# Layer norm, projection and second attention of a two-layer transformer in one block instead of three

### What is the reference?

```python
def _layernorm(x, axis=-1, eps=1e-05):
    m = jnp.mean(x, axis=axis, keepdims=True)
    v = jnp.var(x, axis=axis, keepdims=True)
    return (x - m) / jnp.sqrt(v + eps)
...
        scores = jnp.einsum('bhnd,bhmd->bhnm', q, k) * SCALE
        attn = jax.nn.softmax(scores, axis=-1)
        out = jnp.einsum('bhnm,bhmd->bhnd', attn, v)
        out = out.transpose(0, 2, 1, 3).reshape(B, N, C)
        return out @ Wo.T + bo
```

### Which lines change?

The three blocks become one. The norm of each batch, its projection of queries and keys and its split are written into the lists of the attention block, with two buffers of parts instead of one and of norm tiles by turns. `xT` is read directly (no copy of a batch), and its row of ones is the one that earlier norms wrote. Batch 0's parts are stored first; SyncE, not GpSimd, then loads batch 0's keys and the first nine loads of queries, and only behind these stores batches 1 to 3. TensorE projects values of batch 0 ahead of the first search and those of batches 1 to 3 between its matmuls. GpSimd takes over zeroing, the selector and its two writes into the key buffers. `value_wide` is two tiles, zeroed apart.

The diff, cut to its core:

```diff
-            @block.sync
-            def _(sp):
-                for n, (w, c) in {"q": (wqk, 0), "k": (wqk, DIM), "v": (wv, 0), "o": (wo, 0)}.items():
-                    sp.dma_start(w[0:DIM, c:c + DIM], io[f"L1_attn_W{n}T"]).then_inc(w_in, 16)
-                    sp.dma_start(w[DIM:AUG, c:c + DIM], io[f"L1_attn_b{n}"].unsqueeze(0)).then_inc(w_in, 16)
-                with sp.Fori(0, BATCH) as b:
-                    sp.wait_ge(step, (b + 1) * PROJ_STEPS)
-                    for i in range(PARTS):
-                        sp.dma_start(qD[bass.ds(b * TILES, TILES), i].rearrange("t p c -> p t c"),
-                                     parts[0:DIM, i, :].rearrange("p (t c) -> p t c", t=TILES)).then_inc(q_st, 16)
-                    sp.dma_start(kD[bass.ds(b, 1)].rearrange("a i p n -> (a p) i n"), parts[DIM:128, :, :]).then_inc(k_st, 16)
-                sp.wait_ge(q_st, BATCH * PARTS * 16)
-                sp.wait_ge(k_st, BATCH * 16)
...
-            @block.scalar
-            def _(act):
-                nc.scalar.activation(identb[:, :], ident[:, :], ACT.Copy).then_inc(init, 1)
-                act.wait_ge(sel_done, PARTS + 1)
-                for k in range(2):
-                    nc.scalar.activation(keys[k][MROW:128, :, :], bc_free(sel[MROW:128, :], 128 - MROW, PAD),
-                                         ACT.Copy).then_inc(init, 1)
...
-            @block.vector
-            def _(dve):
-                nc.vector.memset(V[:, :, :, MHD:MHD + 1], 1.0).then_inc(init, 1)
-                nc.vector.memset(oT[DIM:AUG, :], 1.0).then_inc(init, 1)
-                dve.wait_ge(w_in, 16 * 8)
-                nc.vector.tensor_scalar(wqk[:, 0:DIM], wqk[:, 0:DIM], MHD ** -0.5, None, ALU.mult).then_inc(scaled, 1)
-                nc.vector.memset(mparts[:, :], 0.0).then_inc(init, 1)
-                for k in range(QBUFS):
-                    nc.vector.memset(qs[k][64:128, :, :], 0.0).then_inc(init, 1)
-                for k in range(2):
-                    nc.vector.memset(keys[k][64:96, :, :], 0.0).then_inc(init, 1)
...
-        Vw = o.sb("value_wide", [TP, 2, TILES, MH, VSTEP])
+        Vw = [o.sb("value_wide0", [TP, TILES, MH, VSTEP])]
...
+            pool.wait_ge(e_own, 4)
+            nc.gpsimd.memset(keys[0][64:96, :, :], 0.0).then_inc(pinit, 1)
+            for k in range(QBUFS):
+                pool.wait_ge(pinit, k + 1)
+                nc.gpsimd.memset(qs[k][64:128, :, :], 0.0).then_inc(pinit, 1)
+            pool.wait_ge(pinit, QBUFS + 1)
+            nc.gpsimd.memset(mparts[:, :], 0.0).then_inc(pinit, 1)
+            pool.wait_ge(pinit, QBUFS + 2)
+            nc.gpsimd.memset(sel[:, :], 0.0).then_inc(sel_done, 1)
+            for i in range(PARTS):
+                pool.wait_ge(sel_done, i + 1)
+                nc.gpsimd.affine_select(out=sel[:, :], in_=sel[:, :], compare_op=ALU.not_equal, fill=1.0,
+                                        base=-(MROW + MH * i), pattern=[[-1, MH]], channel_multiplier=1).then_inc(sel_done, 1)
+            pool.wait_ge(sel_done, PARTS + 1)
+
+            def set_selector(k):
+                nc.gpsimd.tensor_copy(keys[k][MROW:128, :, :], bc_free(sel[MROW:128, :], 128 - MROW, PAD)).then_inc(sel_set, 1)
+
+            nc.gpsimd.memset(Vw[0][:, :, :, :], 0.0).then_inc(zeroed, 1)
+            pool.wait_ge(zeroed, 1)
+            set_selector(0)
+            pool.wait_ge(sel_set, 1)
+            nc.gpsimd.memset(keys[1][64:96, :, :], 0.0).then_inc(pinit, 1)
+            pool.wait_ge(pinit, PINIT)
+            set_selector(1)
+            pool.wait_ge(sel_set, 2)
...
+                pool.wait_ge(v_cp, 2 * b + 2)
+                if b == 1:
+                    pool.wait_ge(v_cp, 2 * BATCH)
+                    pool.wait_ge(q_st[BATCH - 1], 16 * PARTS)
+                    pool.wait_ge(k_st[BATCH - 1], 16)
+                    pool.wait_ge(v_wide, 1)
+                    nc.gpsimd.memset(Vw[1][:, :, :, :], 0.0).then_inc(zeroed, 1)
+                if b > 0:
+                    pool.wait_ge(k_st[b], 16)
+                    pool.wait_ge(pinit, PINIT)
+                    for i in range(PARTS):
+                        nc.gpsimd.dma_start(keys[b % 2][i * 24:(i + 1) * 24, :, :],
+                                            kD[b].rearrange("j (d h) n -> (j d) h n", h=MH)).then_inc(k_in[b % 2], 16)
+                pool.wait_ge(zeroed, min(b, 1) + 1)
+                pool.wait_ge(w_set, 2)
+                nc.gpsimd.tensor_copy(Vw[b % 2][:, :, :, 0:MHD + 1], V[:, b * TILES:(b + 1) * TILES, :, :]).then_inc(v_wide, 1)
...
+            def store_parts(b):
+                sp.wait_ge(pstep, (b + 1) * PROJ_STEPS)
+                sp.dma_start(kD[b].rearrange("i p n -> p i n"), parts[DIM:128, b % 2, :, :]).then_inc(k_st[b], 16)
+                for i in range(PARTS):
+                    sp.dma_start(qD[b * TILES:(b + 1) * TILES, i].rearrange("t p c -> p t c"),
+                                 parts[0:DIM, b % 2, i, :].rearrange("p (t c) -> p t c", t=TILES)).then_inc(q_st[b], 16)
+
+            store_parts(0)
+            sp.wait_ge(pinit, 1 + QBUFS)
+            sp.wait_ge(k_st[0], 16)
+            for i in range(PARTS):
+                sp.dma_start(keys[0][i * 24:(i + 1) * 24, :, :],
+                             kD[0].rearrange("j (d h) n -> (j d) h n", h=MH)).then_inc(k_first, 16)
+            sp.wait_ge(q_st[0], 16 * PARTS)
             for u in range(QBUFS):
                 load(u)
+            for b in range(1, BATCH):
+                store_parts(b)
+            for b in range(1, BATCH):
+                sp.wait_ge(q_st[b], 16 * PARTS)
             for u in range(QBUFS, UNITS):
                 sp.wait_ge(scored, (u - QBUFS + 1) * XT)
                 load(u)
...
+            for b in range(BATCH):
+                turn_normed(b)
+                if b == 0:
+                    pe.wait_ge(w_in, 16 * 8)
+                    pe.wait_ge(scaled, 1)
+                project_qk(b)
+            for t in range(TILES):
+                last = project_v(0, t)
+            last.then_inc(v_mm, 1)
+            pe.wait_ge(x_cp, BATCH)
+            pe.wait_ge(k_first, 16 * PARTS)
             pe.wait_ge(q_in[0], 16 * PARTS)
             for n in range(AN):
                 search(0, 0, n)
+                b, t = divmod(n, TILES)
+                last = project_v(b + 1, t)
+                if t == TILES - 1:
+                    last.then_inc(v_mm, 1)
+            for t in range(AN - 2 * TILES, TILES):
+                last = project_v(3, t)
+            last.then_inc(v_mm, 1)
+            pe.wait_ge(v_cp, BATCH * 2)
+            pe.wait_ge(identb_set, 1)
             turn_maxima(0)
+            pe.wait_ge(qk_cp, BATCH * 2)
+            pe.wait_ge(sel_set, 1)
+            pe.wait_ge(pinit, 1 + QBUFS)
...
+            def split_qk(b):
+                dve.wait_ge(qk_cp, b * 2 + 2)
+                if b >= 2:
+                    dve.wait_ge(q_st[b - 2], 16 * PARTS)
+                    dve.wait_ge(k_st[b - 2], 16)
+                to = parts[:, b % 2, :, :]
+                pt = Steps(dve, pstep, b * PROJ_STEPS)
+                pt.link(nc.vector.tensor_copy(to[:, 0, :], qk[:, :]))
+                pt.link(nc.vector.tensor_tensor(rest[:, :], qk[:, :], to[:, 0, :], ALU.subtract))
+                pt.link(nc.vector.tensor_copy(to[:, 1, :], rest[:, :]))
+                pt.link(nc.vector.tensor_tensor(to[:, 2, :], rest[:, :], to[:, 1, :], ALU.subtract))
+                assert pt.n == PROJ_STEPS
+
+            centre(0)
+            centre(1)
+            spread(0)
+            scale(0)
+            spread(1)
+            dve.wait_ge(w_in, 16 * 8)
+            nc.vector.tensor_scalar(wqk[:, 0:DIM], wqk[:, 0:DIM], MHD ** -0.5, None, ALU.mult).then_inc(scaled, 1)
+            centre(2)
+            scale(1)
+            nc.vector.memset(V[:, :, :, MHD:MHD + 1], 1.0).then_inc(w_set, 1)
+            nc.vector.memset(oT[DIM:AUG, :], 1.0).then_inc(w_set, 1)
+            spread(2)
+            centre(3)
+            scale(2)
+            split_qk(0)
+            spread(3)
+            scale(3)
+            for b in range(1, BATCH):
+                split_qk(b)
             for n in range(AN):
                 maxima(0, n)
+            dve.wait_ge(pinit, 2 + QBUFS)
             split_maxima(0)
 
...
 def heads_layer(nc, io, H, xT, ident, edge):
-    norm_stage(nc, "norm_mha", H, xT, ident)
     heads_stage(nc, io, H, xT, ident, edge)
```

187 lines of the change are left out of this document (114 added, 73 removed).

### What did one profiled run look like?

How to read it: one execution, slowest core, us unless ns; L and a number is a source line. 1 busy time by engine, 2 the same in 40 slices (tenths; PEclk the granted TensorE clock), 3 DMA queues, 4 the chain that set the end, 5 groups by cost and what they waited for, 6 DMA issues and landing times. The chain is left out here.

```text
span 5434.7 us, 70881 instructions
## 1 busy us (share of the span) xinstructions
PE 4514.4 (83%) x24566; PEld 2740.3 (50%) x24566; DVE 3523.1 (65%) x8760; ACT 2183.2 (40%) x3715; POOL 937.3 (17%) x1106
## 2 busy tenths in 40 slices
PE   7797899999999999999998899999489999961004
PEld 3463344444444444444554555555379899861002
DVE  7546677777777776777654677777455555774325
ACT  1352344444444444444443445444334444320001
POOL 0122111111111111111000000000033320005771
PEclk9555899999999999999999899999589999985556
DMA  2004354666454546564553401110110010000110
GB/s 69 8 1 100 98 139 126 144 118 144 119 139 117 136 119 131 120 136 119 136 135 105 120 25 36 34 26 1 24 25 15 7 20 6 7 2 7 20 14 12
DMA packets 324643, 389.21 MB, mean 72 GB/s; under 512 B 119857, under 2 KB 274749, under 8 KB 323492
## 3 DMA queue, kind: packets, MB, share of 16 engines
q1 hardware_dynamic: 233848, 185.45, 17.0%
q0 software_dynamic: 58368, 172.46, 10.4%
q10 hardware_dynamic: 32076, 26.80, 2.7%
HBM read 313.90 MB, written 70.64 MB: 71 GB/s over the span
## 5 line engine op out<-in xcount | busy, mean ns | idle before, releaser
L1072 PE MATMUL mem_kv<-mem_weights,mem_table 128*128 128x456 f32 x4608 | 1955.7, 546 | 0.0
L1340 DVE SCALAR_TENSOR_TENSOR mem_weights<-mem_above,mem_exps 128x912 f32<-128x912 f32 x1152 | 1272.7, 1105 | 685.5 <-ACT mem_exps L1217 682.5
L1217 ACT ACTIVATE mem_exps<-mem_above 128x912 f32<-128x912 f32 x1152 | 1069.7, 929 | 931.5 <-PE mem_above L1059 931.3
L1072 PEld LDWEIGHTS mem_kv<-mem_weights,mem_table 128*128 128x128 f32 x4608 | 871.5, 189 | 566.9 <-issue 451.0
L1059 PE MATMUL mem_above<-mem_operands,mem_selector 123*128 123x456 bf16 x2304 | 636.6, 357 | 57.8 <-DMA mem_inv_z<-scratch_inv_z 32.5
L2195 DVE TENSOR_REDUCE mha_chunk_max<-mha_max_scores 114x1 f32<-114x342 f32 x864 | 438.5, 513 | 326.4 <-PE mha_max_scores L2063 311.6
L2086 PE MATMUL mha_sums<-mha_probs,mha_value_wide 114*72 114x114 f32 (+1 forms) x5184 | 607.2, 261 | 14.2 <-ACT mha_probs L2177 14.2
L2086 PEld LDWEIGHTS mha_sums<-mha_probs,mha_value_wide 114*72 114x72 f32 (+1 forms) x5184 | 559.4, 143 | 23.3 <-issue 21.3
L1059 PEld LDWEIGHTS mem_above<-mem_operands,mem_selector 123*128 123x128 bf16 x2304 | 218.2, 98 | 574.9 <-issue 462.6
L2177 ACT ACTIVATE mha_probs<-mha_scores 114x912 f32<-114x912 f32 x324 | 297.5, 930 | 377.8 <-PE mha_scores L2075 377.8
L960 POOL DMA_DIRECT2D mem_table<-in_L_ffn_tables_dram x288 | 153.3, 538 | 1365.0 <-PE mem_kv L1072 1359.7
(11 more groups left out here) (591 smaller groups left out, 5257.6 us busy)
## 6 DMA issues: line engine op xcount, KB each, us to landing
mem_table<-in_L_ffn_tables_dram POOLq DMA_DIRECT2D x288, 512.0 KB, 6.0
mem_operands<-scratch_second_scores SPq DMA_DIRECT2D x216, 256.5 KB
mem_operands<-scratch_first_scores SPq DMA_DIRECT2D x288, 128.2 KB
mem_inv_z<-scratch_inv_z SPq DMA_DIRECT2D x72, 228.0 KB
scratch_second_scores<-mem_sel_parts ACTq DMA_DIRECT2D x81, 171.0 KB
scratch_first_scores<-mem_sel_parts ACTq DMA_DIRECT2D x108, 114.0 KB
...
```

The source lines that it names most:

```text
L1072: last = nc.tensor.matmul(acc[k][:, 0:SPAN], table[:, k, ch, :], W[:, J % 3, c, :], start=(ch == 0), stop=(ch == CHUNKS - 1))
L1217: nc.scalar.activation(E[:, J % 2, :, :], psD[J % 2][:, :, 0:SPAN], ACT.Exp).then_inc(exped, 1)
L1340: nc.vector.scalar_tensor_tensor(W[:, J % 3, :, :], psD[J % 2][:, :, 0:SPAN], 0.0, E[:, J % 2, :, :], ALU.is_ge, ALU.mult).then_inc(weight ...
```

### How long did it take before?

| what | us |
|---|---|
| median of 3 runs | 5440.1 |
| lowest, highest | 5429.24, 5451.2 |
| profiled execution, its own time | 5436.34 |
| span of that execution (first to last instruction) | 5434.7 |

### Did it help?

The edit saved 0.56% of the run time.

The changed kernel took 5411.9 us (median of five runs, four of them between 5407.5 and 5418.7), the kernel before 5439.6 in the same comparison: a ratio of 0.9944, 95% interval 0.9932 to 0.9957. The fifth run took 7819.3 us at a granted clock of 0.56, where the others have 0.88, and is not in the ratio. The forecast was 5415.3. What the traces show of the gain is where the prediction put it, in the stretch from the norm's first VectorE instruction to the first scores.

A forecast was written before the change was run, and what follows sets the result against it. Bound: the second attention's start, 123.1 us of mutual waits before the first scores. Split at 46.3, first maximum 74.3, scores 98.3: 24.8 us less, from median 5440.1 to 5415.3 us; range 5390 to 5429.

The forecast's parts named there:

- The port: In the norm, VectorE's tensor_scalars pass GpSimd only between two of its instructions; batch 0's split ends at 46.3 us.
- the list's end: GpSimd's zeroing, value_wide and selector work at the attention's start keeps it busy until 39.1 us after the norm's start.
- the value 0 of that bound: Two-input VectorE operations wait 0 behind a GpSimd memset; otherwise up to a whole memset, moving the chain 4.2 us at most.
- hand-over lost: Rival, chance 0.17: the weights' scaling misses GpSimd's gap in the norm; split ends at 50.8 us, time 5419.8 us.
- Cheap zeroing: Rival, chance 0.10: GpSimd writes bf16 zeros in pairs, 7 us fall out of its list, time 5408 us.
- Port not held: Rival, chance 0.12: VectorE does not wait for GpSimd in the norm; split ends at 22.6 us, time 5391.6 us.
- The term of the stores: Early round trip: a batch's stores land 8.3 us after its split, plus 0.5 for key loads; batch 1's 8.3 again.
- The first search: From first maximum to first scores, with value projections between search matmuls: 24.0 us, against 15.8 before; scores at 98.3 us.
- The loop has the same instructions in the same order: The main loop behind the first scores is unchanged, so the run gets shorter by what the first scores move.
- The clock: Rival, chance 0.06: float32 projections in the search leave the loop at the low clock level; 5473 us.

The follow-up runs named there:

- the three runs: Changed kernel with GpSimd's later list behind the fourth split (5403.5 us), its bf16 work in 32-bit words (5396.6 us), or one more value_wide zeroing (time not used).

### Why was the prediction right?

**The port.** Each step held: memsets at 0.844 ns an element (6.93 us for 8208 bf16), casts of 7.0 where 7.5 was taken, the list's end at 37.9 against 39.1; eight tensor_scalars in the order that was worked through, two in one gap, none of the two-input operations held behind a memset (0.76 us at 3863.44), so the value 0 of that bound was right and "hand-over lost" fell. "Cheap zeroing" fell with the 6.93. "Port not held" fell with the three runs: with the list ahead of the split ending 26 us sooner, 15 sooner or 5.6 later, the split moved by -15.7 (there the first zeroing and the norm's own chain are the bound), -13.8 and +5.6. The Trainium skill (SBUF — State Buffer, Who interferes with whom) says that tensor_scalar and cast can take the port pair that VectorE shares with GpSimd and then wait for a whole GpSimd instruction, and that a reduction never does. The trace agrees: 6.79, 6.99 and 7.03 us for the first, 4.69 for a cast of eight numbers in the run with the projections spread, and a reduction of 0.74 us beside a memset.

**The term of the stores was too small.** From a split's end to its stores' landing 8.3 us were taken from the kernel before, plus 0.5; it took 10.8 the first time, and 10.8 again from the issue of batch 1's stores. The old row had no loads beside its stores; the run without early loads shows 8.6, runs with them 9.7 to 11.2. From the split to the first maximum that makes 32.4 us instead of 28.0, 1.9 more at the first landing and 2.5 at the second; as the split was 1.8 early, the first maximum is 2.6 late.

**The first search was too long.** 24.0 us were summed from TensorE's matmuls, 0.475 and 0.40 us each. By these prices a search matmul and a projection take 0.875 us. In the trace the next pair starts after 0.58:

```profile
3928.83 0.49 PE L2042 MATMUL mha_max_scores<-mha_keys,mha_q 72*114 72x342 bf16 x1
3929.11 0.50 PE L2104 MATMUL mhap_psv<-mhap_wv,normedT 65*114 65x64 f32 x2
3929.41 0.49 PE L2042 MATMUL mha_max_scores<-mha_keys,mha_q 72*114 72x342 bf16 x1
```

The term that was mis-sized, by 5.2 us with what hung on it, is the price of TensorE's pair. The 0.475 is half of the 0.95 from the first start to the last end of two matmuls that go by turns with VectorE's reductions, and the 0.40 is two of 18 passes in a row; in the interleaved stretch the next matmul starts 0.28 to 0.30 us after each. VectorE has eight reductions in 4.58 us, 0.57 each, and 0.57 each in the kernel before (1.14 for a pair). Where the run with the projections spread has none between its search matmuls, these come 0.57 us apart as well:

```profile
3928.56 1.63 PE L2042 MATMUL mha_max_scores<-mha_keys,mha_q 72*114 72x342 bf16 x3
```

So the projections lie beside the reductions. The 18.8 us are the old 15.8, 2.3 of waits for copies and 0.7 that stay open.

**What was left out.** "The loop has the same instructions in the same order" is true of TensorE, not of the time at which GpSimd gets to its scatters. The load of batch 1's keys moved into the first unit, and the loop got 3.7 and 5.4 us longer in the two traces (1.8 to 5.4 in six executions), not all of it shown to be the change's own. The four errors, -1.8, +4.4 (split to first maximum), -5.2 and +4, nearly cancel: that the forecast was closer than its terms is luck. The clock was no matter: the loop rose to the high level 5.6 us after its first scores, as before.

```profile
3946.41:3952.00 5.59, 5.59 (x36) 5.35 (x37) 1.54 (x3) 2.90 (x3) 5.59 (x5) 0.50 0.16 38
3952.00:3966.00 14.00, 13.27 (x147) 12.95 (x146) 7.72 (x15) 4.66 (x5) 7.16 (x8) 0.99 0.37 71
```
